# Products of constants in a prologue's waits, and a down projection turned round

## Chip, cores and metric

The kernel runs on one core of a Trainium2 chip. The metric is the device time in microseconds (us) of one execution; lower is better. The engines are TensorE (PE, with its weight loads PEld), VectorE (DVE), ScalarE (ACT), GpSimd (POOL) and SyncE (SP), which here only issues transfers.

## What is computed

Two layers on x of 8 x 256 x 128 values, in float32. The first pools each position over a masked softmax of a small tanh scorer, normalises, and puts the result through a quantised feed-forward of width 512 with a GELU. The second is a mixture of eight experts and one shared expert (each 128 to 512 and back), followed by a gated feed-forward of width 384 with integer weights:

```python
x = x + L0_ffn(L0_cond(x, ...))            # pooling, layer norm, quantised 128 -> 512 -> 128
h = x
g, u = einsum('bsd,edf->ebsf', h, Wg), einsum('bsd,edf->ebsf', h, Wu)
expert_outs = einsum('ebsf,efd->ebsd', silu(g) * u, Wd)
y = (1 - sg) * einsum('be,ebsd->bsd', gating, expert_outs) + sg * shared(h)
gate, up = einsum('bsd,hd->bsh', y, w_gate / 127), einsum('bsd,hd->bsh', y, w_up / 127)
x = x + einsum('bsh,dh->bsd', silu(gate) * up, w_down / 127)     # the last feed-forward
```

## The kernel before, in words

**Tiles.** The 2048 positions are worked on in NT = 4 tiles of TT = 512 (two batch rows of 256, NBLK = 4 blocks of 128). Nothing is overlapped across cores; within the core every engine has its own instruction stream, written out by hand, and semaphores order them.

**Chunks.** The second layer of a tile is a sequence of chunks g of 128 hidden units: 36 expert chunks (9 experts of 4) and 3 feed-forward chunks. `SEQ` gives the order. Tile 0 has 36 expert chunks. Tiles 1 and 2 have 39: the three feed-forward chunks of the tile before stand at positions 5, 7 and 8 (`FFN_AT`). In tile 3 the three feed-forward chunks of tile 2 stand at the end, and the three of tile 3 come last of all. For a chunk, `gate_up(g)` makes two products on TensorE, each split in three (high by high, high by low, low by high, in `three`), ACT takes the silu, DVE multiplies (`multiply`), ACT rounds to the high part (`high`), and DVE or POOL subtracts for the low part (`low`). `down(g)` then multiplies back. `DUE` says after which chunk's `gate_up` a `down` is issued: six chunks later as a rule (`LAG`), three in the last tile; the downs of positions 4 to 7 all come after position 10, that of position 8 after position 14, and those of 17 to 21 after position 23.

**Two layouts of the down product.** An expert's `down` has the weights on the stationary side and all 512 positions moving, so its result has the 128 output columns on the partitions, and a chunk is three products of 512 columns. The mixture `acc` has the same layout. The feed-forward's `down` has the activations on the stationary side, block by block, so its result has positions on the partitions, as the output wants it; a chunk is 4 x 3 = 12 products of 128 columns:

```python
for j in range(NBLK):
    ins = three(down_ps[:, BANK[k], j * D:(j + 1) * D], h_hi[:, n, j * P:(j + 1) * P],
                h_lo[:, n, j * P:(j + 1) * P], wf_hi[:, 2, c * P:(c + 1) * P],
                wf_lo[:, 2, c * P:(c + 1) * P], c == 0 and j == 0, c == GC - 1, shared=True)
```

DVE's `output(t)` (line 960) adds it to x and SP stores the tile (`store_tile`). `read_ok` counts the readers of `down_ps` in their order (`TAKEN`); `bank_free` makes a group's first `down` wait for the reader of the group before it in its bank.

**First layer.** It is cut into slots 0 to 38 (`layer0`). In the main loop the slots of tile t+1 run beside the chunk positions of tile t on every engine. For tile 0 nothing runs beside them: this is the prologue, in which the weights are also quantised, turned and split (`split_low`, `transpose_ffn0`, `transpose_ffn1`). The slots that matter: 0 turns x; 2 and 3 score; 7 and 8 add mask and maximum (line 1076, then line 1085, which waits for DVE's line 804); 9 pools (line 1094); 16 to 20 the quantised up product (bank_a and bank_b, read by DVE line 863); 22 the GELU; 28, 30, 32, 34 turn a block (line 1119) that 29 to 35 copy (ACT line 610); 30 to 36 multiply it back (line 1125); 38 turns the new x for the main loop (line 1131), whose first product is at line 1160. bank_b is idle from slot 20 to slot 28.

## Time and profile before

| | us |
|---|---|
| three runs | 470.75, 467.58, 470.20 |
| median of them | 470.2 |
| the profiled execution, its own time | 468.07 |
| its span, first to last instruction | 466.1 |
| TensorE busy, weight loads busy | 419.6 and 313.2 |
| DVE, ACT, POOL busy | 308.7, 285.8, 181.7 |
| mean granted TensorE clock | 0.965 |

Times in rows count from the start of the span; a timeline row reads start, duration, engine, line, operation, output from inputs, shape, count, and in brackets how long the engine sat idle before it and what ended that. 1.97 us of the profiled time lie outside the span. The prologue is the span's first 52.7 us, tile 0 lasts to 157.5, tile 1 to 262.9, tile 2 to 368.3, tile 3 and the last three chunks to the end.

### The profile page before, as it was taken

What the parts mean: (1) busy time and instruction counts of PE and PEld (TensorE: products, weight loads), DVE (VectorE), ACT (ScalarE), POOL (GpSimd) and SP (SyncE); (2) the same over time, 40 slices, a digit from 0 to 9 for tenths busy, and PEclk for the clock granted to TensorE, in tenths of its full rate; (3) what the DMA queues carried; (4) which work ended last, traced back from release to release, by engine and by line L of the source; (5) the groups of instructions that cost most, each with busy time, mean ns of one, the idle gap of its engine ahead of it and who ended that gap; (6) DMA issues with size and microseconds to landing.
All of it is one profiled execution on the core that took longest, in us unless ns stands there. A gap on an engine that the chain in (4) does not pass through costs nothing.

```text
span 466.1 us, 6102 instructions
## 1 busy us (share of the span) xinstructions
PE 419.6 (90%) x1922; PEld 313.2 (67%) x1926; DVE 308.7 (66%) x637; ACT 285.8 (61%) x490; POOL 181.7 (39%) x198
## 2 busy tenths in 40 slices
PE   5972798989897999999799999999799999999996
PEld 2641566767565767867467867867477888888885
DVE  2889358779886565777776665677776664554643
ACT  5386565687687447377577547377577466565542
POOL 8211323435443432533552632524552334436330
PEclk9987589999989999999999999999989999999999
DMA  8341022020000000000000000000000000000001
GB/s 255 110 138 45 27 87 69 23 68 24 1 1 0 25 0 0 2 23 2 0 0 1 25 0 1 1 23 2 1 1 1 0 1 1 0 1 1 1 0 46
DMA packets 14767, 11.71 MB, mean 25 GB/s; under 512 B 1424, under 2 KB 11920, under 8 KB 14736
## 3 DMA queue, kind: packets, MB, share of 16 engines
q1 hardware_dynamic: 14496, 11.32, 8.1%
q8 instruction: 15, 0.25, 0.2%
q14 instruction: 16, 0.13, 0.1%
q10 hardware_dynamic: 240, 0.02, 0.0%
HBM read 10.28 MB, written 1.05 MB: 24 GB/s over the span
## 4 chain that ended last, share of the span: by engine, by line
PE 53%; DVE 13%; ACT 11%; issue 7%; POOL 0%; ACTq 0%; DVEq 0%
PE gate_ps L1136 6%; PE down_ps L1136 6%; PE down_ps L1138 5%; PE down_ps L1137 5%; PE up_ps L1136 5%; PE up_ps L1138 5%; PE up_ps L1137 5%; PE gate_ps L1138 5%; PE gate_ps L1137 5%; DVE silu L931 4%; ACT h_hi L620 3%; ACT silu L626 2%; DVE hid L891 2%; ACT hid L601 1%; DVE am L894 1%
## 5 line engine op out<-in xcount | busy, mean ns | idle before, releaser
L529 POOL TENSOR_TENSOR h_lo<-silu,h_hi 128x512 fp32r<-128x512 f32 x102 | 136.7, 1340 | 192.7 <-ACT h_hi L620 192.6
L931 DVE TENSOR_TENSOR silu<-silu,up_ps 128x512 f32<-128x512 f32 x156 | 106.7, 684 | 93.2 <-PE up_ps L1138 61.1
L620 ACT ACTIVATE h_hi<-silu 128x512 fp32r<-128x512 f32 x156 | 98.4, 631 | 113.3 <-DVE silu L931 113.3
L626 ACT ACTIVATE silu<-gate_ps 128x512 f32<-128x512 f32 x156 | 91.5, 587 | 27.1 <-PE gate_ps L1138 19.3
L1136 PE MATMUL up_ps<-xT_hi,wx_hi 128*128 128x512 f32 x144 | 60.3, 418 | 7.7 <-DVE silu L931 7.4
L1136 PE MATMUL gate_ps<-xT_hi,wx_hi 128*128 128x512 f32 x140 | 62.7, 448 | 4.8 <-ACT silu L626 4.8
L919 DVE TENSOR_TENSOR h_lo<-silu,h_hi 128x512 fp32r<-128x512 f32 x54 | 37.3, 690 | 33.8 <-ACT h_hi L620 33.5
L1138 PE MATMUL up_ps<-xT_hi,wx_lo 128*128 128x512 f32 x144 | 57.9, 402 | 0.0
L1137 PE MATMUL up_ps<-xT_lo,wx_hi 128*128 128x512 f32 x144 | 57.7, 401 | 0.0
L1136 PE MATMUL down_ps<-h_hi,wx_hi 128*128 128x512 f32 x144 | 57.5, 399 | 0.0
L1137 PE MATMUL down_ps<-h_lo,wx_hi 128*128 128x512 f32 x144 | 56.9, 395 | 0.0
L1138 PE MATMUL down_ps<-h_hi,wx_lo 128*128 128x512 f32 x144 | 56.9, 395 | 0.0
L1138 PE MATMUL gate_ps<-xT_hi,wx_lo 128*128 128x512 f32 x140 | 56.2, 401 | 0.0
L1137 PE MATMUL gate_ps<-xT_lo,wx_hi 128*128 128x512 f32 x140 | 56.1, 400 | 0.0
L1136 PEld LDWEIGHTS up_ps<-xT_hi,wx_hi 128*128 128x128 f32 x144 | 27.8, 193 | 22.0 <-DVE silu L931 16.3
L1136 PEld LDWEIGHTS gate_ps<-xT_hi,wx_hi 128*128 128x128 f32 x140 | 27.0, 193 | 18.5 <-ACT silu L626 10.8
L1138 PEld LDWEIGHTS up_ps<-xT_hi,wx_lo 128*128 128x128 f32 x144 | 27.7, 192 | 6.6
L1136 PEld LDWEIGHTS down_ps<-h_hi,wx_hi 128*128 128x128 f32 x144 | 27.4, 190 | 6.2
L1137 PEld LDWEIGHTS up_ps<-xT_lo,wx_hi 128*128 128x128 f32 x144 | 27.9, 193 | 5.5
L1138 PEld LDWEIGHTS down_ps<-h_hi,wx_lo 128*128 128x128 f32 x144 | 27.2, 189 | 6.4
L1137 PEld LDWEIGHTS down_ps<-h_lo,wx_hi 128*128 128x128 f32 x144 | 27.3, 189 | 6.3
L1138 PEld LDWEIGHTS gate_ps<-xT_hi,wx_lo 128*128 128x128 f32 x140 | 26.9, 192 | 6.4
(200 smaller groups left out, 619.2 us busy)
## 6 DMA issues: line engine op xcount, KB each, us to landing
stage<-in_L_cond_Wg SPq DMA_DIRECT2D x8, 256.0 KB, 2.9
stage<-in_L_cond_Wu SPq DMA_DIRECT2D x8, 256.0 KB, 2.6
stage<-in_L_cond_Wd SPq DMA_DIRECT2D x8, 256.0 KB, 3.1
xin<-in_x SPq DMA_DIRECT2D x4, 256.0 KB, 2.8
out<-x_all SPq DMA_DIRECT2D x4, 256.0 KB, 2.2
x_all<-in_L_ffn_w SPq DMA_DIRECT2D x2, 256.0 KB, 3.1
b_bc<-in_L_ffn_b SPq DMA_DIRECT2D x1, 256.0 KB, 4.8
g_bc<-in_L_ffn_ln_g SPq DMA_DIRECT2D x1, 256.0 KB, 5.1
```

The lines of the kernel that those rows point to most:

```text
L529: pool.tensor_tensor(h_lo[:, g % RING, :], prod[:, g % 3, :], h_hi[:, g % RING, :].bitcast(F32), ALU.subtract).then_inc(lo_pool_ok, 1)
L601: act.activation(hid[:, j, :], hid[:, j, :], ACT.Identity, bias=magic[:, 0:1], scale=am2[:, 2, j:j + 1]).then_inc(q2f_ok, 1)
L620: act.activation(h_hi[:, g % RING, :], prod[:, g % 3, :], ACT.Copy).then_inc(hi_ok, 1)
L626: act.activation(silu[:, g % 3, :], gate_ps[:, g % 2, :], ACT.Silu).then_inc(silu_ok, 1)
L891: dve.scalar_tensor_tensor(out=hid[:, j, :], in0=hid[:, j, :], scalar=a2[:, j:j + 1], in1=be2_bc[:, :], op0=ALU.mult, op1=ALU.add).then_in ...
L894: dve.tensor_reduce(am2[:, 0, j:j + 1], hid[:, j, :], AX_X, ALU.max, apply_absolute_value=True).then_inc(am2_step, 1)
L919: dve.tensor_tensor(h_lo[:, g % RING, :], prod[:, g % 3, :], h_hi[:, g % RING, :].bitcast(F32), ALU.subtract).then_inc(lo_dve_ok, 1)
L931: dve.tensor_tensor(prod[:, g % 3, :], silu[:, g % 3, :], up_ps[:, g % 2, :], ALU.mult)\
L1136: pe.matmul(dst, w_hi, m_hi, start=first, stop=False, skip_group_check=shared)
L1137: pe.matmul(dst, w_hi, m_lo, start=False, stop=False, skip_group_check=shared)
L1138: return pe.matmul(dst, w_lo, m_hi, start=False, stop=last, skip_group_check=shared)
```

## The change

Two parts, made together.

**Constant products.** `idle(n, bank)` issues n products of the matrix `ones` with itself (128 x 128 by 128 columns, float32) into a PSUM bank that nobody reads at the time. Five are issued before anything else on TensorE, once `ones` is set; then n of them at the end of the prologue's slots as `IDLE_AFTER` says: slot 0: 2, 2: 2, 3: 5, 7: 4, 9: 3, 16, 17, 18: 2 each, 19: 18, 28: 9, 30: 5, 32: 3, 34: 1, 36: 2, 38: 4. These are 69 products. In float32 the trace counts a product as two instructions. Slots 19 and later first wait for `wlo_ok` to be 7.

**Down projection.** The feed-forward's `down` takes the experts' form: three products of 512 columns, output columns on the partitions. ACT copies the finished group from PSUM (`ffn_take`, 128 x 512), TensorE turns it block by block with four float32 transposes (`turn_back`) into bank_b (bank_a for the last tile), and DVE adds it to x from there. In tiles 1 and 2 ACT copies at position 15, where DVE's `output` stood before; TensorE turns at the end of position 21, and DVE adds at position 22. For tile 2, ACT copies after the last tile's `mixture_high`, TensorE turns after the last `gate_up`, and DVE adds after the last `low`; for tile 3 copy, turn and add stand at the very end. SP's store waits for the new count `out_ok`.

```diff
+TURN_BACK_SLOT = 21
+ADD_SLOT = 22
+IDLE_FIRST = 5
+IDLE_AFTER = {0: 2, 2: 2, 3: 5, 7: 4, 9: 3, 16: 2, 17: 2, 18: 2, 19: 18, 28: 9, 30: 5, 32: 3, 34: 1, 36: 2, 38: 4}
...
         @block.sync
             def store_tile(t):
-                sp.wait_ge(read_ok, TAKEN[t, "ffn"])
+                sp.wait_ge(out_ok, t + 1)
...
         @block.scalar
+            def ffn_take(t):
+                act.wait_ge(down_ok, LAST_OF[t, "ffn"] + 1)
+                if t < NT - 1:
+                    at_least(act, fps_ok, t)
+                else:
+                    act.wait_ge(ylo_ok, NT)
+                act.activation(ffn_out(t), down_ps[:, BANK[t, "ffn"], :], ACT.Copy).then_inc(fT_ok, 1)
...
+                    if 0 < t < NT - 1 and DUE[g - 2] < LAST_OF[t - 1, "ffn"] <= DUE[g - 1]:
+                        ffn_take(t - 1)
...
             mixture_high(NT - 1)
+            ffn_take(NT - 2)
             for g in range(BASE[NT], CHUNKS):
                 gate_silu(g)
                 high(g)
+            ffn_take(NT - 1)
...
         @block.vector
             def output(t):
-                dve.wait_ge(down_ok, LAST_OF[t, "ffn"] + 1)
+                dve.wait_ge(fps_ok, t + 1)
                 dve.wait_ge(x1kept, t + 1)
                 rows = x1_all[:, t * NBLK:(t + 1) * NBLK, :]
-                dve.tensor_tensor(rows, down_ps[:, BANK[t, "ffn"], :].rearrange("p (j d) -> p j d", j=NBLK), rows,
-                                  ALU.add).then_inc(read_ok, 1)
+                bank = bank_a if t == NT - 1 else bank_b
+                dve.tensor_tensor(rows, bank[:, :].rearrange("p (j d) -> p j d", j=NBLK), rows, ALU.add)\
+                    .then_inc(out_ok, 1)
...
+                    if 0 < t < NT - 1 and pos == ADD_SLOT:
+                        output(t - 1)
...
-            output(NT - 2)
             for g in range(BASE[NT], CHUNKS):
                 multiply(g)
                 if by_dve(g):
                     low(g)
+            output(NT - 2)
             output(NT - 1)
...
         @block.tensor
             def down(g):
                 pe.wait_ge(hi_ok, g + 1)
                 pe.wait_ge(*low_done(g))
-                if g == FIRST_OF[k]:
-                    at_least(pe, read_ok, bank_free(k))
+                user = last_user(k)
+                if g == FIRST_OF[k] and user is not None:
+                    if user[1] == "ffn":
+                        pe.wait_ge(fT_ok, user[0] + 1)
+                    else:
+                        pe.wait_ge(read_ok, TAKEN[user])
...
+                    w = wf_hi[:, 2, c * P:(c + 1) * P], wf_lo[:, 2, c * P:(c + 1) * P]
+                    first, last = c == 0, c == GC - 1
+                three(down_ps[:, BANK[k], :], *w, h_hi[:, n, :], h_lo[:, n, :], first, last).then_inc(down_ok, 1)
+            def turn_back(t):
+                pe.wait_ge(fT_ok, t + 1)
+                if t < NT - 2:
+                    pe.wait_ge(z_ok, NBLK * (t + 2) + NBLK)
+                bank = bank_a if t == NT - 1 else bank_b
+                for j in range(NBLK):
+                    ins = pe.transpose(bank[:, j * P:(j + 1) * P], ffn_out(t)[:, j * P:(j + 1) * P], ident[:, :])
+                ins.then_inc(fps_ok, 1)
...
+            def idle(n, bank):
+                for _ in range(n):
+                    pe.matmul(bank[:, 0:P], ones[:, :], ones[:, :], start=True, stop=True)
+            pe.wait_ge(const_ok, 5)
+            idle(IDLE_FIRST, up_ps[:, 1, :])
             pe.wait_ge(const_ok, 9)
             for slot in range(END):
...
+                if slot < 19:
+                    idle(IDLE_AFTER.get(slot, 0), up_ps[:, 1, :])
+                elif slot in IDLE_AFTER:
+                    pe.wait_ge(wlo_ok, 7)
+                    idle(IDLE_AFTER[slot], low_bank(6))
...
             for g in range(BASE[NT], CHUNKS):
                 gate_up(g)
+            turn_back(NT - 2)
             downs(BASE[NT], CHUNKS - 1)
+            turn_back(NT - 1)
```

## Rows read from the trace of the kernel before

**Rows 1.** The page, granted TensorE clock in 40 slices of 11.65 us, in tenths.

```profile
PEclk9987589999989999999999999999989999999999
```

**Rows 2.** Busy time by stretch, tile 1 and tile 3: engines, granted clock, DMA share, GB/s.

```profile
157.50:262.90 105.40, 98.93 (x471) 73.17 (x471) 71.70 (x147) 65.65 (x112) 43.97 (x44) 1.00 0.02 6
...
368.30:449.20 80.90, 80.90 (x350) 65.59 (x349) 43.61 (x73) 46.40 (x78) 32.34 (x25) 1.00 0.00 1
```

**Rows 3.** Chain that ended last, in order of time: start, us, what (tile 1).

```profile
159.78 0.44 PE bank_a L1052 x4
...
195.42 1.30 DVE lnx L844 x2
...
241.63 0.51 PE up_ps L1136
```

**Rows 4.** Timeline of tile 1: feed-forward's first down, then idle ahead of DVE and ACT.

```profile
187.55 0.30 PE L1136 MATMUL down_ps<-wf_hi,h_hi 128*128 128x128 f32 x1 [0.61 <-DVE acc L945]
...
202.81 0.69 DVE L919 TENSOR_TENSOR h_lo<-silu,h_hi 128x512 fp32r<-128x512 f32 x1 [1.54 <-ACT h_hi L620]
...
204.14 0.63 ACT L620 ACTIVATE h_hi<-silu 128x512 fp32r<-128x512 f32 x1 [0.87 <-DVE silu L931]
...
218.40 2.47 DVE L869 BATCH_NORM_STATS2 stats<-hid 128x6 f32<-128x512 f32 x4 [1.25 <-ACT hid L597]
```

**Rows 5.** Timeline of the prologue's opening, slots 3 to 9.

```profile
8.51 1.86 PE L1061 MATMUL bank_b<-hid,vsel 32*2 32x256 f32 x4 [0.41 <-ACT hid L571]
...
9.22 4.06 POOL L499 TENSOR_SCALAR kind_id<-ident_bf,kind_all 128x128 bf16<-128x128 bf16 x6
...
10.29 1.86 PE L1065 MATMUL bank_a<-vcol,hid 32*128 32x1 f32 x8
...
14.58 0.41 DVE L804 TENSOR_TENSOR mrow_two<-hid,mrow_two 2x256 fp32r<-2x256 f32 x1
...
16.25 0.79 PE L1085 MATMUL bank_a<-mrow_two,neg_sel 34*128 34x512 f32 x1
...
18.03 1.16 PE L1094 MATMUL bank_a<-xin,hid 128*128 128x129 f32 x8 [0.74 <-ACT hid L578]
...
19.02 1.06 PE L1094 MATMUL bank_b<-xin,hid 128*128 128x129 f32 x8
```

**Rows 6.** Busy time by stretch, two microseconds of the prologue.

```profile
42.00:44.00 2.00, 0.26 (x3) 0.29 (x4) 1.90 (x6) 1.56 (x3) 0.00 (x0) 0.50 0.00 0
```

**Rows 7.** Timeline, slots 28 to 38 and the first chunks of tile 0.

```profile
40.63 0.45 PE L1119 MATMUL bank_b<-ident_bf,q 128*128 128x128 bf16 x4 [4.55 <-ACT q L606]
...
43.74 0.58 PE L1119 MATMUL bank_b<-ident_bf,q 128*128 128x128 bf16 x4 [2.66 <-ACT q2T L610]
...
52.73 0.76 PE L1160 MATMUL gate_ps<-xT_hi,wx_hi 128*128 128x512 f32 x1 [0.94 <-issue]
...
57.80 0.60 ACT L626 ACTIVATE silu<-gate_ps 128x512 f32<-128x512 f32 x1 [0.71 <-PE gate_ps L1138]
...
58.42 0.39 PE L1136 MATMUL gate_ps<-xT_hi,wx_hi 128*128 128x512 f32 x1
```

**Rows 8.** Timeline of the end: feed-forward of tile 2, then that of tile 3.

```profile
448.49 0.39 PE L1136 MATMUL down_ps<-h_hi,wx_hi 128*128 128x512 f32 x1
...
449.18 0.22 PE L1136 MATMUL down_ps<-wf_hi,h_hi 128*128 128x128 f32 x1
...
450.19 1.28 POOL L529 TENSOR_TENSOR h_lo<-silu,h_hi 128x512 fp32r<-128x512 f32 x1 [2.89 <-ACT h_hi L620]
...
450.96 1.05 DVE L953 TENSOR_TENSOR y_lo<-acc,y_hi 128x512 fp32r<-128x512 f32 x1 [0.70 <-ACT y_hi L631]
...
453.15 0.45 PE L1136 MATMUL gate_ps<-y_hi,wf_hi 128*128 128x512 f32 x1
...
461.07 0.30 PE L1136 MATMUL down_ps<-wf_hi,h_hi 128*128 128x128 f32 x1 [0.46 <-DVE h_lo L919]
...
462.63 0.69 DVE L960 TENSOR_TENSOR x_all<-down_ps,x_all 128x512 f32<-128x512 f32 x1 [1.71 <-PE down_ps L1138]
```

More of the change, by code:

```diff
@@ L106, in build, with last_user @@
     BANK = {k: 1 if k == (NT - 2, "ffn") else 0 if k[1] == "ffn" else k[1] % 2 for k in FIRST_OF}
[L108 to L110 removed]
+    TAKEN = {k: n + 1 for n, k in enumerate(sorted((q for q in LAST_OF if q[1] != "ffn"), key=LAST_OF.get))}
+    def last_user(k):
         earlier = [q for q in FIRST_OF if BANK[q] == BANK[k] and FIRST_OF[q] < FIRST_OF[k]]
[L113 removed]
+        return max(earlier, key=FIRST_OF.get) if earlier else None
     DUE = []
@@ L1132, in layer0, with three @@
                     ins.then_inc(x1T_ps, 1)
-            def three(dst, w_hi, w_lo, m_hi, m_lo, first, last, shared=False):
-                pe.matmul(dst, w_hi, m_hi, start=first, stop=False, skip_group_check=shared)
-                pe.matmul(dst, w_hi, m_lo, start=False, stop=False, skip_group_check=shared)
-                return pe.matmul(dst, w_lo, m_hi, start=False, stop=last, skip_group_check=shared)
+            def three(dst, w_hi, w_lo, m_hi, m_lo, first, last):
+                pe.matmul(dst, w_hi, m_hi, start=first, stop=False)
+                pe.matmul(dst, w_hi, m_lo, start=False, stop=False)
+                return pe.matmul(dst, w_lo, m_hi, start=False, stop=last)
             def gate_up(g):
@@ L1182, in down @@
                     a = 2 * F + f * P
-                    ins = three(down_ps[:, BANK[k], :], wx_hi[:, e, a:a + P], wx_lo[:, e, a:a + P], h_hi[:, n, :],
-                                h_lo[:, n, :], f == 0, f == FC - 1)
-                else:
-                    for j in range(NBLK):
-                        ins = three(down_ps[:, BANK[k], j * D:(j + 1) * D], h_hi[:, n, j * P:(j + 1) * P],
-                                    h_lo[:, n, j * P:(j + 1) * P], wf_hi[:, 2, c * P:(c + 1) * P],
-                                    wf_lo[:, 2, c * P:(c + 1) * P], c == 0 and j == 0, c == GC - 1, shared=True)
-                ins.then_inc(down_ok, 1)
+                    w = wx_hi[:, e, a:a + P], wx_lo[:, e, a:a + P]
+                    first, last = f == 0, f == FC - 1
+                else:
+                    w = wf_hi[:, 2, c * P:(c + 1) * P], wf_lo[:, 2, c * P:(c + 1) * P]
[9 more added lines that the diff above has]
+                ins.then_inc(fps_ok, 1)
             def downs(first, last):
```

14 lines of the change are left out of this document (10 added, 4 removed).

## The prediction, made before the result was known

> **What bounds the kernel now.** I read the page first: TensorE is busy for 90% of the span and no other engine for over 66%, so a microsecond of TensorE's work saved is worth up to a microsecond, if it lies where TensorE sets the pace. The busy time by stretch says where that is. In tile 3 TensorE is busy for all of 80.90 us; in tile 1 it is idle for 6.5 of 105.4 [rows 2]. The chain that ended last says which part of a tile those 6.5 us belong to. In tile 1 it runs on TensorE up to 195.42, then mostly through DVE and ACT, with a stretch of TensorE from about 203 to 213, and comes back to TensorE for good at 241.63 [rows 3]. That middle stretch is the next tile's layer norm, GELU and second norm (slots 12 to 29), which DVE and ACT do beside the chunks. TensorE's work saved before it counts, saved inside it mostly doesn't, and work added inside it is mostly free. The prologue is different again: one long chain of short steps across engines, with TensorE waiting. There the granted clock matters, since a step of TensorE on that chain takes twice the time at 1.2 GHz. The page shows the fifth slice, 46.60 to 58.25, at half clock, and the fourth in part [rows 1]; the two microseconds from 42 are at 0.50, after TensorE had sat idle for 4.55 us before 40.63 [rows 6, 7]. In the opening the printed clock is 1.00, but the durations say otherwise: four instructions over 256 columns take 1.78 us from 8.51 to 10.29, 0.445 each, where at 18.03 eight over 129 columns take 0.99, 0.124 each [rows 5]. Per column that is 1.7 ns against 0.96, so TensorE worked at its lower level until about 16.5 and at the upper one after.
>
> **Down projection, main loop.** Twelve narrow products give way to three wide ones. At the end three chunks of narrow products take 453.15 - 449.18 = 3.97 us, 1.32 each; one chunk of wide ones takes 449.18 - 448.49 = 0.69, so 0.70 with rounding [rows 8]. The saving is 0.62 us a chunk. The Trainium skill (TensorE: Matmul & The Clock Gate, Back-to-back issue gap) puts a sustained stream with weight loads at 81 ns for 128 columns and 131 ns for 512; by that the saving would be 12 x 0.081 - 3 x 0.131 = 0.58 us. The trace has 110 and 230 ns, so both of its figures are lower than what this kernel does, and the saving is nearly the same.
>
> Of the twelve chunks, two a tile in tiles 1 and 2 are issued after position 10, at 187.55 in tile 1, on TensorE's part of the chain [rows 3, 4]: 4 x 0.62 = 2.5 us gained. The third (position 8, issued after position 14 at about 196.6) lies inside the middle stretch and I count it at nothing, at most 0.62 each. The wait of 0.61 at 187.55 is for DVE's reading of the bank and stays.
>
> Added there: ACT's copy (as long as its other copies of 128 x 512, 0.63) at position 15. Right after silu of position 15 ACT sits idle for 0.87 until 204.14 [rows 4], which covers it; were it not covered it would cost up to 0.63 a tile, since `high` and the next silu queue behind it and TensorE waits for that silu. DVE's add (0.69, line 960) leaves a place with 1.54 us of idle time after it and goes to one with 1.25 us before 218.40 [rows 4]: nothing either way. Four transposes at position 21 cost TensorE 0.44 on the chain at 159.78 [rows 3]; at position 21 they lie inside the middle stretch, where TensorE then has five downs piled up while ACT does the GELU: nothing, at most 0.44 a tile. Their wait for `z_ok` is for a DVE instruction two chunks old, and `low` and the products behind them are not late. The store of a tile moves some 16 us later, and SP's next load is not due before slot 37. Sum for tiles 1 and 2: -2.5, bounds -3.7 and -0.4.
>
> **Down projection, end.** TensorE's 3.97 us for tile 2's chunks become 2.1, but the last chunk's low part comes from POOL, done at 450.19 + 1.28 = 451.47, so its products end at about 452.2; y_lo is done at 452.0 [rows 8]. The last three `gate_up` start at 452.2 instead of 453.15: -0.95, not -1.87. From there to the last `down` at 461.07 the chain is silu, multiply, high, low per chunk, unchanged. ACT's copy of tile 2 fits ahead of the first silu to within 0.1. After 461.07 the old path is 1.56 us to DVE's add at 462.63 [rows 8]. The new one: three wide products and their latency, 0.95; copy 0.63; four transposes with their latency, 0.65 (0.44 with the group pipelined); three hand-overs of some 0.05: 2.4. That is +0.85. The end is thus -0.1, with bounds -0.4 and +0.5, the latter if the two last stores, now issued within 3 us of each other, slow each other. So the whole of the second part is worth -2.6, though it takes 12 x 0.62 - 4 x 0.44 = 5.7 us of TensorE's work away.
>
> **Constant products, price of one.** The trace has none. The nearest rows are the float32 products: two instructions of 128 columns, at the upper clock 2 x 0.124 = 0.25 us, at the lower 0.445 [rows 5].
>
> **Slots 16 to 38.** I lay n times 0.25 beside TensorE's idle time behind each slot. Slot 19: 18 make 4.5 against 4.55. Slot 28: 9 make 2.25 against 2.66 [rows 7]. In the same timeline, worked out from neighbouring rows that repeat this pattern, slot 30 has 1.25 against 1.53, slot 32 0.75 against 0.93, slot 34 0.25 against 0.26, slot 36 0.5 against 0.45, slot 38 1.0 against the 0.94 before 52.73 [rows 7]. Slots 9, 16, 17 fit; slot 18 is over by 0.1. So they are covered, with 0.2 lost, if the clock stays up. What they bring if it does: on the path at the end of the prologue stand the turning of the fourth block, its product, and the last turn of x1. The group of four at 40.63 took 0.45 and the one at 43.74 took 0.58 [rows 7]; three such steps give 0.5, less the 0.2. Then tile 0 starts at the upper clock. From 52.73 to 58.42 are twelve wide products and one turn of x, 5.69 us [rows 7]; at the upper clock they are 12 x 0.233 + 0.44 = 3.24, so 2.45 less. ACT is what takes over: its second silu at 57.80 waited for TensorE [rows 7]; with the gate product ready at 55.4 and ACT's own queue before it (the table load ends at 53.7) it starts at about 55.75, 2.05 earlier. I take -2.0 there, and -2.3 with the prologue's end; bounds -3.0 (all of both) and 0.
>
> **Opening, slots 0 to 9.** The first five end at about 4.0 and push the first turn by 0.15. The two after slot 2 stand between the score product and the next: 0.2 if at the lower clock. The five after slot 3 and four after slot 7 stand on TensorE's path: from 8.51 to 16.25 it hardly waits, and DVE's maximum that line 1085 also needs was ready at 14.99 [rows 5]. At the lower clock nine cost 9 x 0.445 = 4.0, less what is won when the clock then rises under the masks and the last four: +2.5 in all. At the upper clock throughout, the scores, the split and the masks shrink by half; then POOL's masks, done at 13.28 [rows 5], let slot 7 start at 13.35, it ends at 14.25, four products at 15.2: -1.05. In between, with the clock up for part of it, about 0. I take +0.5. The end of this stretch is on the path of everything later (exponent, pooling, norm), so it counts in full.
>
> **The sum.** -2.5 - 0.1 - 2.3 + 0.5 = -4.4 us; with 0.2 for steps of TensorE in slots 16 to 20 that were at half clock, -4.6. Against the profiled execution's own 468.07 that is 463.5. The three runs shown lie at 467.6 to 470.8, and the profiled one 2.1 below their median; where the clock fell in each I can't see. I put the forecast between 463.5 and 470.2 - 4.6 = 465.6, rounded to 464.8: the sum plus 1.3, and the same 1.3 goes on every rival.
>
> **Rivals.**
>
> (a) *The opening pays for its products.* The clock doesn't rise before the masks, since between the first products and them stand products with few columns or rows of the array, in 5.7 to 12.1 of the trace before, which didn't raise it there. Then +2.5 instead of +0.5: 466.8. The Trainium skill (TensorE: Matmul & The Clock Gate, PE-mode transpose) says that transposes don't count as busy to the clock gate; by that the turn of x at 3.83 is a hole between the constant products and this rival gains. Chance 0.20.
>
> (b) *The opening is won.* The first five and the two behind slot 0 raise the clock before the scores: -1.05 instead of +0.5, and drops of the clock that other executions have in the prologue go too: 462.5. Chance 0.15.
>
> (c) *The head start of tile 0 is swallowed.* ACT was busy from 57.8 to 64 with weight splits, and PE then waits for the tanh at slot 3; if that order holds by something that didn't move, -2.0 is lost: 466.8. Against it: its weights had landed by 40 us. Chance 0.12.
>
> (d) *The products don't hold the clock*, the case on the other side. Then each group costs 0.445 a product against covers that fit 0.25: slot 28 +1.35, slots 30 and 32 +1.1, slots 34, 36 and 38 +1.5, together +3.9; the 2.3 aren't won, the opening costs 2.5, and only the -2.6 of the down projection stands. 468.07 + 1.3 - 2.6 + 2.5 + 3.9 = 473.2. It decides from the point where the clock falls between 41 and 52 us in spite of them; over half a product's difference in price is enough, as the covers are nearly full. Against it: the clock rose at about 16.5 once full-width products had been issued from 12.1 on, and it was still up at 40, at the end of that idle time, which 18 products now fill. Chance 0.07.
>
> (e) *Copy and turn land on the path* in tiles 1 and 2 and at the end: +0.63 and +0.44 a tile and +0.5 at the end: 467.4. Chance 0.06.
>
> **How the numbers follow.** The forecast has 0.40; its own range, from an opening 1 us either way and 0.5 elsewhere, is 463.2 to 466.4. Faster by over 1%, the least that a measurement of this kernel can tell from no change, means under 465.5. That takes two thirds of the forecast, all of (b) and little of the rest: 0.46. Slower by over 1% means over 474.9, which only (d) with some more reaches: 0.04. The rest is 0.50. The range of 461.5 to 468.5 leaves out (d) and the far ends of (b), (c) and (e).
>
> **What would show it.** Right: a granted clock of 1.00 from 36 to 58 us; line 1160 some 0.3 us earlier than the opening's shift alone; tile 0's third gate product 2.0 to 2.5 us earlier relative to it; in tiles 1 and 2 a distance from first product to first product of 104.2 instead of 105.4; the last gates 0.95 earlier relative to the last tile's start, and the last add at the old distance plus 0.85 from the last `down`. Line 1085 before 16.25 speaks for (b), after 18 for (a). Wrong: half clock between 41 and 52, silus of tile 1's position 16 late behind the copy, or a tile length unchanged, which would mean that another engine sets the pace before position 13 too.

## The result, and the profile after

The changed kernel takes 461.11 us (median of four runs, 460.49 to 462.80) against 470.3 for the one before (four runs, 467.58 to 470.75): ratio 0.9835, 95% interval 0.9807 to 0.9864, so 1.4 to 1.9% faster. The forecast of 464.8 had the direction right and was 3.7 us too cautious; the time lies 0.4 below the lower end of the range. The size of the gain depends on the runs of the kernel before: the medians here are 9.2 us apart, but the experiments below ran that kernel another 41 times, with a median of 468.36, and against that the gain is 7.3.

The profiled execution took 461.24, with a span of 459.4 and a mean granted clock of 0.988 (before: 468.07, 466.1 and 0.965). The two spans differ by 6.7 us, and these are accounted for below. Lines of the changed kernel: 1254 constant products, 1230 `turn_back`, 653 `ffn_take`, 987 `output`, 1190 a tile's first product (1160 before), 1166 to 1168 `three` (1136 to 1138 before).

The page of the kernel after, granted clock in 40 slices (of 11.5 us):

```profile
PEclk9999999999999999999999989999999999999998
```

Of the 8, 7, 5 and 8 at the third to sixth place of [rows 1] (the prologue and the start of tile 0) nothing is left. Busy time by stretch of the kernel after (start:end and length in us, then PE, PEld, DVE, ACT, POOL with counts, clock, DMA share, GB/s): tile 1, the last tile to 442.20 (0.3 us short of where the stretch of [rows 2] ends), and the two microseconds of [rows 6]:

```profile
152.31:256.41 104.10, 97.36 (x448) 71.39 (x447) 71.70 (x147) 66.16 (x113) 43.95 (x44) 1.00 0.02 6
361.63:442.20 80.57, 80.57 (x348) 65.35 (x347) 43.27 (x73) 46.42 (x78) 32.34 (x25) 1.00 0.00 1
42.00:44.00 2.00, 1.41 (x17) 1.45 (x18) 1.90 (x6) 1.48 (x3) 0.00 (x0) 1.00 0.00 0
```

Tile 1 is 104.10 long instead of 105.4, with DVE as busy as before, and at 42 us the clock is 1.00 instead of 0.50. The timeline of the kernel after, opening, late prologue, tile 1 and end; a row is start, duration, engine, line and so on, as in [rows 4, 5]:

```profile
7.93 1.02 PE L1090 MATMUL bank_b<-hid,vsel 32*2 32x256 f32 x4
11.06 1.27 PE L1254 MATMUL up_ps<-ones 128*128 128x128 f32 x10
13.68 0.60 PE L1105 MATMUL bank_a<-mask,kind_id 128*128 128x128 bf16 x6 [1.35 <-POOL kind_id L513]
14.56 1.11 PE L1254 MATMUL up_ps<-ones 128*128 128x128 f32 x8
15.60 0.49 PE L1114 MATMUL bank_a<-mrow_two,neg_sel 34*128 34x512 f32 x1
17.08 1.16 PE L1123 MATMUL bank_a<-xin,hid 128*128 128x129 f32 x8 [0.76 <-ACT hid L592]
...
34.51 4.18 PE L1254 MATMUL gate_ps<-ones 128*128 128x128 f32 x36
39.47 0.40 PE L1149 MATMUL bank_b<-ident_bf,q 128*128 128x128 bf16 x4 [0.78 <-ACT q L620]
49.91 1.06 PE L1254 MATMUL gate_ps<-ones 128*128 128x128 f32 x8
50.92 0.47 PE L1190 MATMUL gate_ps<-xT_hi,wx_hi 128*128 128x512 f32 x1
54.36 0.40 PE L1166 MATMUL gate_ps<-xT_hi,wx_hi 128*128 128x512 f32 x1
...
196.69 0.58 ACT L653 ACTIVATE fT<-down_ps 128x512 f32<-128x512 f32 x1
197.66 0.63 ACT L634 ACTIVATE h_hi<-silu 128x512 fp32r<-128x512 f32 x1 [0.39 <-DVE silu L957]
209.05 0.60 PE L1230 MATMUL bank_b<-ident,fT 128*128 128x128 f32 x4
210.60 0.68 DVE L987 TENSOR_TENSOR x_all<-bank_b,x_all 128x512 f32<-128x512 f32 x1
211.93 0.69 DVE L895 BATCH_NORM_STATS2 stats<-hid 128x6 f32<-128x512 f32 x1 [0.65 <-ACT hid L611]
...
445.72 0.39 PE L1166 MATMUL gate_ps<-y_hi,wf_hi 128*128 128x512 f32 x1
453.58 0.47 PE L1166 MATMUL down_ps<-h_hi,wf_hi 128*128 128x512 f32 x1 [1.05 <-DVE h_lo L945]
454.56 0.60 ACT L653 ACTIVATE acc<-down_ps 128x512 f32<-128x512 f32 x1 [1.84 <-PE down_ps L1168]
455.21 0.82 PE L1230 MATMUL bank_a<-ident,acc 128*128 128x128 f32 x4 [0.69 <-ACT acc L653]
456.06 0.69 DVE L987 TENSOR_TENSOR x_all<-bank_a,x_all 128x512 f32<-128x512 f32 x1 [2.03 <-PE bank_a L1230]
```

**Opening.** The two score products at 7.93 (four instructions) take 1.02 where [rows 5] has 1.86: the upper clock from the first of them on. Slot 8 starts at 15.60 (16.25 before) and pooling at 17.08 (18.03 before).

**Late prologue.** The products after slot 19 end 0.78 us before the first turn of a block, which takes 0.40 instead of 0.45. The first product of tile 0 is at 50.92 instead of 52.73, the third chunk's gate at 54.36 instead of 58.42: 3.44 behind it, not 5.69 [rows 7].

**Tile 1.** ACT's copy fits between two of its instructions, and ACT is idle for 0.39 after it. The turning and the add fit as well; DVE is idle for 0.65 before the norm.

**End.** The last gates start at 445.72. From the last `down` to DVE's add it takes 456.06 - 453.58 = 2.48 instead of 1.56 [rows 8].

To see where the time came from I laid the two traces side by side by chunk and took, for each chunk, the start before less the start after. The first product of each tile, the first of the last three gates, the last add and the end of the span give:

| | before | after | ahead | won in the stretch that ends here |
|---|---|---|---|---|
| tile 0 | 52.73 | 50.92 | 1.81 | 1.81, prologue |
| tile 1 | 157.52 | 152.31 | 5.21 | 3.40, tile 0 |
| tile 2 | 262.90 | 256.41 | 6.49 | 1.28, tile 1 |
| tile 3 | 368.31 | 361.63 | 6.68 | 0.19, tile 2 |
| last gates | 453.15 | 445.72 | 7.43 | 0.75 |
| last add | 462.63 | 456.06 | 6.57 | -0.86 |
| end of the span | 466.1 | 459.4 | 6.7 | 0.13 |

Within a tile, by the first up product of each chunk: in tile 0, 2.25 is won by the third chunk (52.73 to 59.1 before, 50.92 to 55.0 after) and 1.17 at positions 4 and 5. In tile 1 the two kernels keep in step up to position 10, and from 10 to 11 1.29 is won (the downs of two chunks, wide for narrow). At position 22, behind the turning, 0.46 is lost, and it is made up by position 26. Tile 2 has the same 1.29 at the same place, but at positions 4 and 5 it loses 1.5, of which 0.44 is made up by position 10, so that 1.1 stays.

These gains and losses at positions 4 and 5 are no work that was added or removed. Busy time by stretch, first the kernel before, then the one after:

```profile
64.00:69.00 5.00, 5.00 (x19) 4.19 (x19) 0.98 (x3) 1.23 (x3) 2.42 (x3) 0.66 0.24 66
```

```profile
267.00:272.00 5.00, 5.00 (x19) 4.12 (x19) 1.43 (x3) 1.34 (x3) 2.14 (x4) 0.66 0.00 0
```

At both places the granted clock falls to its lower level for part of five microseconds: in tile 0 before, in tile 2 after. It happens at the same place of the work, where the scores of the next tile (slots 2 and 3) run beside positions 3 to 5.

### The profile page after: what moved, and what is told of

Same layout as the page of the kernel before. It is cut to its first block, busy times and chain, and to the rows that moved or that the text cites. A ratio compares the mean times of both kernels' runs of the same rounds, so it can differ in the third digit from the quotient of the medians.

```text
span 459.4 us, 6207 instructions
## 1 busy us (share of the span) xinstructions
PE 420.8 (92%) x1972; PEld 315.1 (69%) x1972; DVE 308.5 (67%) x637; ACT 287.9 (63%) x494; POOL 183.7 (40%) x198
## 3 DMA queue, kind: packets, MB, share of 16 engines
HBM read 10.28 MB, written 1.05 MB: 25 GB/s over the span
## 4 chain that ended last, share of the span: by engine, by line
PE 55%; DVE 13%; ACT 9%; issue 7%; POOLq 0%; POOL 0%; ACTq 0%; DVEq 0%
PE gate_ps L1166 6%; PE up_ps L1166 6%; PE down_ps L1166 6%; PE down_ps L1168 5%; PE up_ps L1168 5%; PE down_ps L1167 5%; PE up_ps L1167 5%; PE gate_ps L1167 5%; PE gate_ps L1168 5%; DVE silu L957 4%; ACT h_hi L634 2%; ACT silu L640 2%; DVE hid L917 2%; DVE am L920 2%; ACT hid L615 1%
```

## The experiments

Three theories were open after the result. One: the gain is the forecast's sum, with the opening won instead of lost. Two: the opening's products bring nothing, and the rest of the gain comes from the late ones and the downs. Three: a good part is neither, but stretches at half clock that one execution has and another hasn't. Times are medians; "before" is the kernel before on the same chip in the same comparison (468.44 for the first four, 14 runs; 467.82 for the next four, 7 runs; 468.31 for the three after, 9 runs; 469.6 for the last, 11 runs). The changed kernel itself was timed only beside the 470.3 of the result, and was not run again. A difference of less than a microsecond between two medians of different comparisons therefore shows little, and the readings below rest on traces laid side by side by chunk.

**Constant products alone.** The kernel before with `idle`, and its own down projection.

```diff
-                three(down_ps[:, BANK[k], :], *w, h_hi[:, n, :], h_lo[:, n, :], first, last).then_inc(down_ok, 1)
+                for j in range(NBLK): ...   # the feed-forward's 12 narrow products, as before
```

> The constant products of the change, with the down projection as before. Theory A (the clock theory): they are worth what the two traces differ by ahead of tile 1, 5.2 us: 1.8 in the prologue, 2.25 in the first three chunks of tile 0, and 1.2 because a stretch at half clock in tile 0 is gone. So some 465 us against 470.3. Theory B (the drop in tile 0 is chance, not an effect of the products): 4.0 us, 466.3. Rival C (most of the change's gain is the down projection): under 3 us, 467.5 or more.

Measured: 466.41 (463.69 to 468.81, 10 runs), ratio 0.9956 [0.9925, 0.9986]. The start of tile 0 is won in full: from its first product to the third chunk's first up product it is 4.2 us, 4.1 in the changed kernel and 6.4 before. The opening isn't. Timeline of this run:

```profile
9.48 1.05 PE L1067 MATMUL bank_a<-vcol,hid 32*128 32x1 f32 x8
10.45 1.75 PE L1045 MATMUL gate_ps<-stage,ident 128*128 128x512 f32 x2
16.33 0.49 PE L1087 MATMUL bank_a<-mrow_two,neg_sel 34*128 34x512 f32 x1
```

The one-column products still run at the upper clock, as in the changed kernel, but right behind them the weight split's first product (two instructions) takes 1.75 instead of 1.12: the clock has fallen again, and slot 8 stands at 16.33, where it stood before. More stretches at half clock follow in the tiles (at 62, 126, 229 and 335 us), and one from 458 to the end. Ahead of tile 1 this profile is 3.3 ahead of the kernel before (157.52 against 154.23), and 1.5 of that is lost again behind the last gates, which are 14.4 from the end instead of 12.9. Of the distance to the changed kernel, 5.3 us in the medians, the downs are some 2.5; in the profiles nearly all of the rest is clock. The median meets the 466.3 of theory B, but by luck: it was reckoned from 470.3, and against the 468.44 of its own comparison the gain is 2.0, less than theories A and B forecast and the size that rival C named.

**Down projection alone.** No constant products.

```diff
-IDLE_FIRST = 5
-IDLE_AFTER = {0: 2, ...}
+IDLE_FIRST = 0
+IDLE_AFTER = {}
```

> The down projection of the change, with no constant products at all. Theory A and B: 1.3 us in tile 1, 1.3 in tile 2, 0.8 before the last three gates, less 0.9 behind the last down product: 2.5 us less than before, 467.8, with line 1160's first product still at about 52.7 us and the clock at half between 41 and 58. Rival C: 5 us or more, 465 or less.

Measured: 463.41 (463.10 to 466.61, 5 runs), ratio 0.9909 [0.9876, 0.9942]. The prologue is that of before, half clock from 39 to 57 included; tile 0 starts at 52.12 and reaches the third chunk's up product 6.1 later. The 2.3 between this kernel and the changed one are what the constant products bring.

The expectation of 467.8 was missed by 4.4 us, and by the numbers rival C came out: 5.0 less than before, where the downs were to bring 2.5. The trace says what the rest is. It is 4.5 ahead of the kernel before at the end of the span: 0.6 at the start of tile 0 and 1.7 within tile 0, where the edit changes nothing, and 2.2 behind it (1.25, 0.8 and 0.8 in the other tiles, less 0.7 at the end). Tile 0 has no half clock at positions 3 to 5 here and had it before, and tile 2 has it here. So the downs are worth about what theories A and B say, and 2.3 in these two profiles is nothing that the edit did; in the medians the two parts alone (5.0 and 2.0) add up to 7.0 against the 7.3 of both, but how they divide it is not to be read from the medians.

**Without the opening's products** (those before slot 0 and after slots 0, 2, 3 and 7).

```diff
-IDLE_FIRST = 5
-IDLE_AFTER = {0: 2, 2: 2, 3: 5, 7: 4, 9: 3, 16: 2, ...}
+IDLE_FIRST = 0
+IDLE_AFTER = {9: 3, 16: 2, ...}
```

> The changed kernel without the products ahead of and behind slots 0, 2, 3 and 7; those from slot 9 on stay. Theory A: the scores run at half clock as before, the mask row's product (slot 8) starts at 16.25 instead of 15.60, and pooling 0.65 to 0.95 later: 462.0 against 461.1. Rival D (the opening costs what it brings, since nine products lie on TensorE's path): within 0.3 us of the changed kernel. Rival E (without them the clock isn't up for what follows either): over 2 us slower.

Measured: 461.63 (461.35 to 462.09, 4 runs), ratio 0.9853 [0.9828, 0.9877]. Slot 8 at 16.20, tile 0 at 51.84. Against the changed kernel's 461.11 (460.49 to 462.80) that is a gain of 0 to 0.6 from 18 products, though the changed kernel's profiled execution has the mask row and pooling 0.6 and 0.9 ahead of this one's. The next runs offer a reason: the clock doesn't always stay up behind the one-column products.

**Without the late products** (after slots 19 and later).

```diff
-IDLE_AFTER = {..., 18: 2, 19: 18, 28: 9, 30: 5, 32: 3, 34: 1, 36: 2, 38: 4}
+IDLE_AFTER = {..., 18: 2}
```

> The changed kernel without the products behind slot 19 and later. Theory A: the clock falls at about 40 and stays at half until some 5 us into tile 0, which costs 0.6 in slots 34 to 38 and 2.25 in the first three chunks: 464.0 against 461.1. Rival F (the clock would hold at the new, denser pace without them): under 1 us slower.

Measured: 463.42 (462.95 to 465.24, 4 runs), ratio 0.9897 [0.9865, 0.9928]. Timeline and busy time by stretch of this run:

```profile
40.11 0.61 PE L1149 MATMUL bank_b<-ident_bf,q 128*128 128x128 bf16 x4 [4.80 <-ACT q L620]
52.12 0.76 PE L1190 MATMUL gate_ps<-xT_hi,wx_hi 128*128 128x512 f32 x1 [0.84 <-issue]
```

```profile
42.00:44.00 2.00, 0.78 (x8) 0.78 (x8) 1.90 (x6) 1.51 (x3) 0.00 (x0) 0.50 0.00 0
```

The lower clock of [rows 6] is back, tile 0 starts at 52.12, and its third up product comes 5.3 later instead of 4.1. In the medians the late products are worth 2.3 us, the forecast's number. The traces show 1.7 of it as theirs: 0.57 from pooling to the start of tile 0 and 1.17 in its first three chunks. The tile starts another 0.6 later because in this execution the clock fell in the opening too (pooling at 17.71 instead of 17.08), which these products don't touch.

**Without the four products after slot 7.**

```diff
-IDLE_AFTER = {..., 3: 5, 7: 4, 9: 3, ...}
+IDLE_AFTER = {..., 3: 5, 9: 3, ...}
```

> The changed kernel without the four products behind slot 7. In its trace the masks wait for POOL and end at 14.56, VectorE's maximum is ready at 13.6, and the four fill the time to 15.60. Theory A (they stand on the path and the clock doesn't need them): slot 8's product starts at 14.6 and all later 0.95 earlier, 0.9 us less than the changed kernel. Rival G (without them the clock falls before the split products of slot 9): no gain, steps of the pooling at half clock.

Measured: 460.66 (459.51 to 462.70, 4 runs), ratio 0.9847 [0.9808, 0.9886]. Slot 8 is 0.89 earlier, and so is everything up to tile 0, which starts at 50.05:

```profile
14.71 0.50 PE L1114 MATMUL bank_a<-mrow_two,neg_sel 34*128 34x512 f32 x1
```

So these four stand on the path and cost 0.9 us, in the profile; in the medians half of that shows, within the noise.

**The last tile's down in its old form**, read by DVE straight from PSUM, the other tiles as changed.

```diff
+                if k == (NT - 1, "ffn"):
+                    for j in range(NBLK): ...   # 12 narrow products into down_ps
...
-            turn_back(NT - 1)
```

> The changed kernel with the feed-forward of tile 3 alone in the old form: twelve narrow products a chunk, added straight from PSUM, no copy and no turning at the end. Theory A: from the last down's first product to the add 1.56 us as before, instead of 2.48: 0.9 us less than the changed kernel, and nothing else moves. Rival H (the end is set by the last low parts and stores anyway): within 0.3 us.

Measured: 462.68 (461.26 to 464.93, 4 runs), ratio 0.9891 [0.9846, 0.9935]. From the first of the last gates (448.15) to the end of the span (461.0) it is 12.85 instead of 13.68: the 0.83 of the tail are won. The time isn't, since this kernel's profile has half clock at 10, twice from 61 to 69, at 228 and at 269. Tile 0 alone is 1.6 longer than in the changed kernel. That is theory three at work, and a single comparison with a kernel that differs only at the end would have been read wrongly.

**Scores apart.** Slot 3 has two groups of score products: two on 32 rows and four of one column, eight instructions in the trace (the expectations speak of these as eight products). The second group goes to slot 4, so that chunk work lies between the two. Nothing is added or removed.

```diff
                     ins.then_inc(srow_ps, 1)
+                if slot == 4:
                     for j in range(NBLK):
```

> The changed kernel with the eight one-column score products of slot 3 moved to slot 4 on TensorE, so that the next tile's score products (a stationary side of 32, 2 and 128 columns with few rows or few moving columns) stand at two positions with a gate and up group between them. Theory I (the drops of the clock at positions 3 to 5 of a tile come from the near 3 us in a row in which TensorE waits or does only those): no drop at positions 3 to 5 in the profile, times at the lower end of the changed kernel's and closer together, up to 1 us less in the median. Rival J (the drops fall where they fall): drops there as before, and the same time within 0.5 us.

Measured: 458.53 (458.26 to 458.80, 4 runs), ratio 0.9796 [0.9773, 0.9820]: 2.6 us less than the changed kernel in the medians (1.8 by the two ratios, whose intervals overlap; 2.8 in the profiled spans), and a spread of 0.5 instead of 2.3. Timeline in tile 2, first the changed kernel, then this one:

```profile
265.71 1.02 PE L1090 MATMUL bank_b<-hid,vsel 32*2 32x256 f32 x4 [0.56 <-ACT hid L585]
266.66 1.05 PE L1094 MATMUL bank_a<-vcol,hid 32*128 32x1 f32 x8
267.64 0.65 PE L1166 MATMUL gate_ps<-xT_hi,wx_hi 128*128 128x512 f32 x1
268.94 0.63 PE L1166 MATMUL up_ps<-xT_hi,wx_hi 128*128 128x512 f32 x1
```

```profile
265.00 1.02 PE L1090 MATMUL bank_b<-hid,vsel 32*2 32x256 f32 x4 [0.54 <-ACT hid L585]
265.95 0.50 PE L1168 MATMUL gate_ps<-xT_hi,wx_hi 128*128 128x512 f32 x1
267.54 1.05 PE L1096 MATMUL bank_a<-vcol,hid 32*128 32x1 f32 x8
268.52 0.50 PE L1168 MATMUL gate_ps<-y_hi,wf_hi 128*128 128x512 f32 x1
```

In the changed kernel a wait, four instructions on 32 rows and eight of one column follow each other, and the next wide product takes 0.65 and the ones behind it 0.63. With wide products in between they stay at 0.50 and 0.39. The opening's clock stays up too, and pooling is at 16.59. Something new is a stretch at half clock from 142 to 147 (positions 33 to 35 of tile 0), which costs this profile 1.6; it is in three of the four profiles with the scores apart and in none of the ten others, and why wasn't found out.

Most of the gain isn't clock, though. Laid side by side, the two traces run at the same clock through the first eleven chunks of tiles 0 and 1 (1.00 in both from 159 to 186), and this kernel still wins 0.96 and 0.87 there; the tile 1 of every kernel with the scores apart takes 103.2 to 103.3 from first product to first product, that of every other kernel with the wide downs 104.1 to 104.2. In tile 2 it wins 2.0, of which 1.1 is the missing half clock, and the new stretch at 142 takes 1.6 back. The reason for the steady part stands in tile 1, first the changed kernel, then this one:

```profile
165.91 0.41 DVE L802 COPY hid<-bank_b 2x256 f32<-2x256 f32 x1
...
177.59 1.16 PE L1123 MATMUL bank_a<-xin,hid 128*128 128x129 f32 x8 [0.65 <-ACT hid L592]
```

```profile
165.09 0.40 DVE L802 COPY hid<-bank_b 2x256 f32<-2x256 f32 x1
...
176.95 1.08 PE L1125 MATMUL bank_a<-xin,hid 128*128 128x129 f32 x8
```

DVE's copy of the score row stands behind its multiply of position 4, which waits for TensorE. With the four one-column products (0.98 us) out of the way that multiply and the copy come 1.0 earlier after the tile's first product, ACT's exponent 0.9 earlier, and TensorE no longer waits 0.65 for it before pooling. By position 8 the two kernels are level again; the 0.9 is won between positions 8 and 10, most of it where that wait stood.

**Price of TensorE's work in the middle stretch.** Four more constant products at slot 7 in tiles 0 to 2 and four before the turning in tiles 1 and 2.

```diff
+                    if t > 0:
+                        idle(4, bank_b)                     # slot 7
...
                     pe.wait_ge(z_ok, NBLK * (t + 2) + NBLK)
+                    idle(4, bank_b)                         # before the turning
```

> The changed kernel with four more constant products (1.0 us of TensorE) at two places of a tile: behind slot 7's waits (tiles 0, 1 and 2, three times) and ahead of the turning at position 21 (tiles 1 and 2). It shows where TensorE's work is paid for. Theory A: each 1.0 at slot 7 moves everything after it by 1.0, and those at position 21 push the next products by 1.0 and are made up for by position 26: 3.0 us more in all. Rival K (TensorE sets the pace all through a tile): 5 us more. Rival L (it sets it nowhere in a tile with a next one): under 1 us.

Measured: 463.78 (2 runs), ratio 0.9909 [0.9872, 0.9945]; its span is 2.9 longer than the changed kernel's, the 3.0 of theory A, but not by these products: the number came out by luck. Aligned by chunk, each group (1.05 us) sets TensorE back by 0.9, which is made up two positions later at slot 7 and four positions later at the turning; 0.3 to 0.4 stays, in tile 2 only. The rest is clock: half clock at 10 us and at 62. So TensorE's work is all but free at positions 8 and 21, whereas the wide form of two chunks' downs after position 10 saves its full 1.29, and the one-column products ahead of position 4 cost 0.9 of their 1.0.

**Joined**: scores apart, last tile narrow, no products after slot 7. **Joined, without the opening's products.** **The changed kernel without the 18 products after slot 19.**

```diff
-IDLE_AFTER = {0: 2, 2: 2, 3: 5, 7: 4, 9: 3, 16: 2, 17: 2, 18: 2, 19: 18, 28: 9, ...}
+IDLE_AFTER = {0: 2, 2: 2, 3: 5, 9: 3, 16: 2, ...}          # joined, with the diffs of the two kernels above
...
+IDLE_FIRST, IDLE_AFTER = 0, {9: 3, 16: 2, ...}             # joined, without the opening's
...
+IDLE_AFTER = {..., 7: 4, 9: 3, ..., 18: 2, 28: 9, ...}     # changed kernel without slot 19's
```

> The changed kernel with three edits together: no products behind slot 7, tile 3's feed-forward in the old narrow form, and the score products of slot 3 at two positions. Theory A with I (the edits add up, since they lie in the opening, the end and the tiles' first positions): from the 458.5 of the last edit alone another 0.9 and 0.8 off, 456.8. Rival M (the products behind slot 7 are needed to hold the clock once the scores are apart, since the score products in the prologue then come later): half clock in the opening, over 458.

> The three edits together, and also no constant products ahead of slot 9 at all. Theory D (the opening's products are worth nothing on average, since the clock rises under them in some executions only and falls again around 10 us): within 0.5 us of the three edits with them. Theory A (they are worth 0.65 to 0.95 at slot 8, as in the changed kernel's profile): 0.7 to 1.5 us slower, slot 8's product at 16.2.

> The changed kernel without the 18 products behind slot 19 alone. Theory A (it is TensorE's long wait before the first turn of slot 28 that lets the clock fall; the products of slots 28 to 38 then run at half clock and can bring it back): the clock is at half from 38 or 40 for some time and back before tile 0 starts; each product then takes 0.44 and those of slots 28 and 30 overrun their cover: 1 us slower in all. Rival N (the later products hold it by themselves): no half clock, no change. Rival O (once down it stays down until tile 0, as without any): 2.5 to 4 us slower.

Measured: 459.45 (459.09 to 460.45, 5 runs; ratio 0.9814 [0.9787, 0.9841]), 462.18 (461.50 to 462.88, 5 runs; 0.9865 [0.9841, 0.9890]) and 462.02 (459.98 to 462.84, 4 runs; 0.9857 [0.9824, 0.9891]). The gains don't add: joined is 0.9 slower than the scores apart alone (459.45 against 458.53, and 0.9 in the spans as well), though its end is shorter by 0.8. Its timeline and a stretch of it:

```profile
15.13 0.50 PE L1118 MATMUL bank_a<-mrow_two,neg_sel 34*128 34x512 f32 x1 [0.58 <-DVE mrow_two L829]
16.62 1.65 PE L1127 MATMUL bank_a<-xin,hid 128*128 128x129 f32 x8 [0.75 <-ACT hid L592]
```

```profile
17.00:21.00 4.00, 4.00 (x24) 3.78 (x24) 2.38 (x14) 0.93 (x2) 0.00 (x0) 0.57 0.02 8
```

With the one-column products later, slot 8 waits for DVE and no longer for TensorE, so taking the slot 7 products away wins nothing; and behind the idle time that they had filled, the clock falls under the pooling and the weight turns, and tile 0 starts at 52.09 instead of 50.45. In this version the opening's products are worth more: without them tile 0 starts at 54.43 and the time is 2.7 longer.

Without the 18 products the clock falls at 38 but is back by 45, where the next groups run, and tile 0 reaches its third up product 4.2 us after its first product, as in the changed kernel. Leaving them out costs nothing lasting in this trace; the 24 of slots 28 to 38 carry the head start. Its profile has the opening's and the scores' half clock as well, which is enough for the 0.9 in the medians.

**Scores apart and last tile narrow**, all constant products kept: these two diffs and nothing else.

```diff
+                if slot == 4:
                     for j in range(NBLK):
...
+                if k == (NT - 1, "ffn"):
+                    for j in range(NBLK): ...   # 12 narrow products into down_ps
...
-            turn_back(NT - 1)
```

> The kernel with slot 3's eight one-column products moved to slot 4, all constant products kept, and besides the last tile's feed-forward down in its old form of narrow products, read by DVE without copy and turning. If the two gains add (the end 0.8 shorter, as it was in the run with the narrow last tile alone), the slot 9 start at about 17.1 as in the run with the scores apart, the last gates to the end of the span 12.2 instead of 13.0, and the time 457.7. If the order of half-clock stretches in the main loop depends on chance, the end is 0.8 shorter all the same, but one or two more stretches at positions 3 to 5 of a tile cost 1.2 to 1.6 each, and the time is 459 to 461. If the copy in the last tile was not the cost, the end doesn't move and the time is 458.5.

Measured: 457.9 (456.21 to 460.00, 6 runs), ratio 0.9764 [0.9734, 0.9793], the lowest of all, though its interval overlaps that of the scores apart alone. Page and timeline of it:

```profile
PEclk9999999999999999999999999999999999999999
```

```profile
449.50 0.30 PE L1170 MATMUL down_ps<-wf_hi,h_hi 128*128 128x128 f32 x1 [0.45 <-DVE h_lo L944]
451.06 0.69 DVE L989 TENSOR_TENSOR x_all<-down_ps,x_all 128x512 f32<-128x512 f32 x1 [1.11 <-PE down_ps L1172]
```

The end is 454.4 - 441.63 = 12.77 instead of 13.68, and the path from the last `down` to the add is 1.56 again, as in [rows 8]. The half clock at 142 is absent in this profile (1.4 of the 2.2 by which its span is below that of the scores apart); the other 0.8 is the end.

Of the three theories none stands alone. The downs (2.5 us) and the late products (1.7 to 2.3) are the forecast's. The opening was won in the profiled execution, but not in most of the others. And half clock at positions 3 to 5 moved some 1.1 us from one tile to another, which cancels in the two profiles of the change and doesn't in those of the single parts.

## Why the prediction was right, and where it was off

**Down projection, main loop: right.** Forecast -2.5, measured 1.29 in each of tiles 1 and 2, both between position 10 and 11: -2.6. The third chunk won nothing, and copy, turning and add cost nothing, as forecast from the idle time beside them [rows 4]; the run with more work at the same place shows that TensorE's work there is made up within four positions. The saving measured 0.645 a chunk, where the forecast had 0.62 from this kernel's rows. The estimate by the figures in the Trainium skill (TensorE: Matmul & The Clock Gate, Back-to-back issue gap) was 0.58.

**Down projection, end: right.** Gates 0.75 earlier (forecast 0.95), tail +0.92 (forecast +0.85). The run with the narrow last tile confirms the tail, by 0.83. Part of it moves with the clock: from the last gates to the end, the profiles with the wide last tile take 13.5 to 14.0, and those with the narrow one 12.8 to 12.9, except that of the products alone with its half clock from 458 on: 14.4.

**Slots 16 to 38 and the start of tile 0.** The head start was forecast at 2.0 and is 2.25. From the first product to the third chunk's up product the kernel before takes 6.4, those without the late products 6.1 and 5.3, those with them 4.1 to 4.4: what the products win depends on when the clock comes back by itself, which was at 58, 57 and 55 us. Rival (c) fell, since ACT moved along. The steps of the prologue behind slot 9 were put at 0.5 (0.5 + 0.2 less 0.2 lost) and gave 1.81 - 0.95 = 0.86. The term was too small by 0.36. For 0.2 of it the trace has a reason: the covers weren't full, the 18 products end 0.78 us before the turn that follows, so nothing was lost there. The rest was not traced. Rival (d) fell by the clock of 1.00 at 42 us, rival (e) by the ACT and DVE rows above.

**Opening: the step that failed.** I took +0.5, between +2.5 and -1.05. The profiled execution gave -0.95: rival (b). But it isn't (b) in general. Of the seven profiles with the opening's products and slot 3 as it was, two (the changed kernel and the one without slot 7's) keep the upper clock through the opening, and in five it falls right behind the one-column products and slot 8 stands at 16.2 to 16.4, even with before. Rival (a) was wrong on one point in all seven: the first products do raise the clock before the scores. Its reason, that products with few columns and rows don't hold the clock, fits what followed in those five and in tiles 0 and 2, but it isn't all: in tile 1 the same products follow the same wait, and in none of the ten profiles did the clock fall there. The Trainium skill (TensorE: Matmul & The Clock Gate, PE-mode transpose) says that transposes don't count as busy in the way that other products do; by that the turn of x at 3.90 would have been a hole. The clock was up by 7.93 all the same, and no run here takes the turn away, so this trace neither bears the rule out nor refutes it.

**What had no term: half clock inside the tiles.** The forecast treated the clock as settled once tile 0 ran. A drop at positions 3 to 5 sets TensorE back by 1.2 to 1.6 us at position 6 (3.1 where two followed each other), and 0.5 to 1.6 of it is left at position 10. It comes in tile 0 (five profiles) or tile 2 (eight), never in tile 1. All ten profiles with slot 3 as it was have at least one; none of the four with the one-column products moved has any. In the two profiled executions they cancel (1.17 won in tile 0, 1.1 lost in tile 2), so the account closes without them. In the changed kernel and most of its variants the slower runs are those with the lower mean clock (460.49 at 0.990, 462.80 at 0.982), which fits drops as the cause of their spread; only one execution of each kernel was traced. Drops at positions 26 to 31, where DVE and ACT set the pace, leave nothing behind.

**The base.** The sum without +1.3 was 463.5 against the profiled 461.24: 1.45 of the 2.3 is the opening, 0.36 the rest of the prologue, 0.25 the head start. The 1.3 was the wrong way to carry the base over. It came from three runs with a median of 470.2; the 41 later ones have 468.36, 0.3 above the profiled execution. Nor are the kernel's slower executions those with more half clock: the slower half of the 41 has a mean clock of 0.961 and 2.52 us outside the span, the faster half 0.962 and 2.51. What makes them slower stays open. Outside the span lie 1.96 to 3.24 us before (mean 2.57 in 14 runs) and 1.78 to 1.84 in the changed kernel. With the products alone it is 2.06 in the mean; in every kernel with the wide downs the mean is 1.85 or less, with the products or without, and with a narrow last tile too. So 0.4 to 0.8 us of the gain lies outside the span. Either part alone brings most of it (0.5 the products, 0.7 the downs); its cause stays open.

## What to carry to other kernels

Ask of each product that is added or saved at which position it stands: here the same microsecond of TensorE was worth all of it after position 10, 0.9 ahead of position 4, where DVE's next step waits for TensorE, and nothing at positions 8, 15 and 21. Filling TensorE's waits with constant products pays where a wait stands on the path and wide work follows within the same stretch (some 2 us here), and costs its full price where TensorE itself is late (0.9 for four constant products). Look for short products that nobody needs yet and that stand ahead of work on which another engine waits: moving four of them, eight instructions, behind the six products of a chunk's `gate_up` won 0.9 us a tile at an unchanged clock. That the half clock at positions 3 to 5 went with them, and with it much of the spread, is a second gain, of 1.1 in one tile of the traced execution.

## What the runs showed of the hardware

- Eight instructions of one column on 32 rows (four products), after four on 32 rows (two products) and a wait of 0.56, were followed by the lower clock although TensorE was busy throughout: the next wide products started 0.43 us apart (267.64 and on) instead of 0.23. With six wide products between the two groups it didn't happen in any of four profiles, with them adjacent it happened in at least one tile of each of ten, though never in tile 1, where the same products stand. What decides between the tiles isn't known.
- The page can print a clock of 1.00 where the instructions run at the lower level: [rows 5] has four instructions of 256 columns in 1.86 us, and the same four take 1.02 us with the constant products before them, both under a printed 1.00. In an opening the durations are the better witness.
- Products of a constant matrix that is all ones raised and held the clock: the score products ran at the upper level from 8.6 us or earlier in every profile with products ahead of them, and at the lower until past 10 in every one without; and two microseconds at 0.50 became 1.00, with TensorE busy for 1.41 of 2.00.
- Stretches at half clock stand in different tiles in profiles of kernels whose work at those places is the same: at positions 3 to 5 of tile 0 before, of tile 2 with the downs alone and in the changed kernel, of both without the 18 products. Two profiles of unlike kernels so differ by 1 to 3 us for no edit of theirs. Laying them side by side chunk by chunk tells this apart from a gain; a span doesn't.
